# Projection of a layer chain on one Trainium2 core: turning the heads on VectorE, normalising out of PSUM, one root for two units

**Profile.** One profiled execution on the slowest core, in us unless ns is written; L12 is line 12 of the kernel. 1 busy time (PEld: TensorE's weight loads), 2 busy tenths in 40 slices (PEclk: granted clock), 3 DMA queues, 4 the chain that ended last, 5 costly groups with the idle time before them and its releaser, 6 DMA issues. The chain is left out here.

```text
span 2646.7 us, 56785 instructions
## 1 busy us (share of the span) xinstructions
PE 2444.7 (92%) x15904; PEld 2163.4 (82%) x15904; DVE 1839.6 (70%) x3953; ACT 1642.3 (62%) x4298; POOL 1376.4 (52%) x1482
## 2 busy tenths in 40 slices
PE   8999999996897999999989989889998799999998
PEld 7777777774887998999988989889998577777776
DVE  4499999996887887888878878788887522222222
ACT  4466666664786777888877877777787522222221
POOL 0499999997444444444434444444343344544443
PEclk9999999998999999999989999999999899999999
DMA  5233333333898777777777777777675733333332
GB/s 189 96 96 101 103 94 94 95 108 108 295 319 289 240 266 258 246 260 255 257 248 247 259 261 252 258 271 260 238 264 181 232 96 95 101 97 94 100 97 63
DMA packets 418709, 495.41 MB, mean 187 GB/s; under 512 B 35986, under 2 KB 339138, under 8 KB 416068
## 3 DMA queue, kind: packets, MB, share of 16 engines
q1 hardware_dynamic: 372868, 347.19, 40.2%
q0 software_dynamic: 45760, 147.31, 16.6%
HBM read 290.94 MB, written 88.08 MB: 143 GB/s over the span
## 5 line engine op out<-in xcount | busy, mean ns | idle before, releaser
L835 PE MATMUL banks<-a_probsT,a_v 128*128 128x128 f32 x4096 | 562.5, 282 | 120.1 <-ACT a_probsT L691 110.5
L835 PEld LDWEIGHTS banks<-a_probsT,a_v 128*128 128x128 f32 x4096 | 515.2, 197 | 128.1 <-issue 128.0
L737 DVE TENSOR_TENSOR a_kqlo<-a_kqraw,a_kqhi 128x672 fp32r<-128x672 f32 x512 | 437.5, 855 | 149.5 <-ACT a_kqhi L675 149.4
L675 ACT CAST a_kqhi<-a_kqraw 128x672 fp32r<-128x672 f32 x512 | 381.6, 746 | 181.5 <-DMA a_kqraw<-a_kcache 157.4
L747 DVE CUSTOM_DVE_ANT_0 a_scores<-banks,a_mask 128x544 f32<-128x544 f32 x512 | 368.2, 719 | 108.2 <-PE banks L796 87.8
L684 ACT ACTIVATE a_probs<-a_scores,a_nmax 128x544 f32<-128x544 f32 x512 | 387.4, 757 | 6.4 <-DVE a_nmax L747 3.8
L691 ACT COPY a_probsT<-banks 128x512 f32<-128x512 f32 x512 | 300.5, 587 | 118.5 <-PE banks L810 117.4
L794 PE MATMUL banks<-a_kqhi 128*128 128x272 f32 x1024 | 345.2, 337 | 28.0 <-DVE a_kqlo L737 28.0
L1045 POOL DMA_INDIRECT f_down<-in_down,f_down_now x192 | 217.1, 1131 | 244.9 <-PE banks L1226 199.5
L657 POOL DMA_INDIRECT a_v<-in_v_rows,a_vrow_now x256 | 282.2, 1102 | 114.4 <-issue 62.4
L441 PE MATMUL banks<-p_wh,p_xh 128*128 128x512 f32 x768 | 315.0, 410 | 7.6 <-DVE p_wl L343 7.4
(11 more groups left out here) (125 smaller groups left out, 5036.5 us busy)
## 6 DMA issues: line engine op xcount, KB each, us to landing
a_kqraw<-a_kcache SPq DMA_DIRECT2D x880, 128.0 KB
q_scratch<-p_rot_out SPq DMA_DIRECT2D x128, 256.0 KB, 2.3
a_kqraw<-q_scratch SPq DMA_DIRECT2D x64, 512.0 KB
o_scratch<-a_oT SPq DMA_DIRECT2D x128, 256.0 KB
f_o_raw<-o_scratch SPq DMA_DIRECT2D x128, 256.0 KB, 2.8
a_kqraw<-in_k_cacheT SPq DMA_DIRECT2D x144, 128.0 KB
p_wraw<-in_w_all SPq DMA_DIRECT2D x12, 1024.0 KB, 5.4
v_scratch<-p_vout SPq DMA_DIRECT2D x32, 256.0 KB, 2.0
```

Source lines behind the costliest of these rows:

```text
L675: act.copy(kqhi[:, n % RING, :].rearrange("d (j s) -> d j s", s=PSIZE), kqraw[:, par, :, n % HK, :])\
L737: dve.tensor_tensor(kqlo[:, n % RING, :].rearrange("d (j s) -> d j s", s=PSIZE), kqraw[:, par, :, n % HK, :], kqhi[:, n % RING, :].bitcast ...
L835: last = pe.matmul(ps[:, OUT_BANK + half, P * place:P * place + P], v[:, b_par, j, D * (n % HK):D * (n % HK) + D], probsT[:, par, j, :], s ...
```

**Old kernel.**

| what | value |
| --- | --- |
| time, median of 3 runs | 2652.79 us (2639.35 to 2660.49) |
| span of the profiled execution | 2646.7 us |
| busy: TensorE, VectorE, ScalarE, GpSimd | 92%, 70%, 62%, 52% of the span |
| units of k and q, first to last normalising multiply | 105.2 to 640.6 us of the span |
| 330 to 430 us: TensorE, VectorE, ScalarE, GpSimd busy | 98.31, 93.58, 66.29, 95.06 us of 100 |
| granted TensorE clock there | 1.00 of full speed |

**Task.**

```python
B, S, HID = 64, 32, 512; D, HQ, HK = 128, 32, 8; EPS = 1e-06
def _rmsnorm(t, w):
    var = jnp.mean(t * t, axis=-1, keepdims=True)
    return t * jax.lax.rsqrt(var + EPS) * w
def _rope(t, pos):
    ...
    t1, t2 = (t[..., :D // 2], t[..., D // 2:])
    return jnp.concatenate([t1 * cos - t2 * sin, t2 * cos + t1 * sin], axis=-1)
q = jnp.einsum('bsd,ed->bse', x, Wq).reshape(bsz, seqlen, HQ, D)
k = jnp.einsum('bsd,ed->bse', x, Wk).reshape(bsz, seqlen, HK, D)
v = jnp.einsum('bsd,ed->bse', x, Wv).reshape(bsz, seqlen, HK, D)
q = _rope(_rmsnorm(q, q_norm_w), pos)
k = _rope(_rmsnorm(k, k_norm_w), pos)
...
scores = jnp.einsum('bqhd,bkhd->bhqk', q, k_all) * SCALE
```

**Change tried.** In `project`, for k and q:

- ScalarE no longer copies the unit to SBUF first. It squares it in PSUM, and three units later scales each head by its inverse root mean square while copying it out of PSUM.
- The mean of squares moves from GpSimd to VectorE, and is made once for two units; GpSimd's power follows for the two at once.
- VectorE transposes the sum of the cosine and sine products in blocks of 32x32, straight into the tile that is stored. TensorE's transposes, their copies out of PSUM, and the normalising multiply go.
- The features of k and q are stored in the order of `D_ORDER`; the cached keys are laid out on the host in the same order, so that scores are unchanged.
- The matmuls go through eight banks instead of four, and a bank is free once the unit has been scaled out of it.

```diff
+DV = 32
+DB = D // DV
+D_ORDER = np.arange(D).reshape(DB, DV).T.reshape(D)
...
+        BANKS = 8
+        LAG = 3
+        STORE_LAG = 4
...
+            def invert_rms(pair, n):
+
+                g, par = TILES * (pair - 1) + n // 2, (n // 2) % 2
+                pool.wait_ge(mean_sq_ready, g + 1)
+                wait(pool, proj_ready, 2 * g - 2)
+                pool.tensor_tensor(rinv[:, par, :, :].rearrange("p u h -> p (u h)"), mean_sq[:, par, :],
+                                   minus_half[:, :], ALU.pow).then_inc(rinv_ready, 1)
+
+            def turn_by_sin(pair, n, side, first):
+
+                r, par, t = PAIR * (pair - 1) + n, n % 2, n % TILES
+                pool.wait_ge(proj_ready, r + 1)
+                wait(pool, rotated_ready, r - 1)
...
+                pool.tensor_tensor(by_sin[:, par, :, :].rearrange("p h (a c) -> p h a c", a=2), swapped,
...
             def body(pair, kind):
...
                 for n in range(PAIR):
...
+                    if kind > 0 and n % 2 == 1:
+                        invert_rms(pair, n)
+                    m = n - LAG
+                    if rot_kind(kind, m):
+                        turn_by_sin(pair, m, 0 if rot_kind(kind, m) == "k" else 1, kind == 1 and m == 0)
...
+            def square_sums(pair, n):
+
+                g, par = TILES * (pair - 1) + n // 2, (n // 2) % 2
+                act.wait_ge(mm_done, PAIR * pair + n + 1)
+                if n % 2 == 0:
+                    wait(act, mean_sq_ready, g - 1)
+                for h in range(HPC):
+                    last = act.activation(square[:, n % 4, h, :], ps[:, n % BANKS, D * h:D * h + D], ACT.Square,
+                                          accum_out=ss[:, par, n % 2, h:h + 1])
+                last.then_inc(ss_ready, 1)
+
+            def normalize(pair, n):
 
                 r, par = PAIR * (pair - 1) + n, n % 2
...
+                act.wait_ge(rinv_ready, TILES * (pair - 1) + n // 2 + 1)
+                wait(act, rotated_ready, r - 1)
+                for h in range(HPC):
+                    last = act.activation(proj[:, par, h, :], ps[:, n % BANKS, D * h:D * h + D], ACT.Copy,
+                                          scale=rinv[:, (n // 2) % 2, par, h:h + 1])
+                last.then_inc(proj_ready, 1)
...
+            def mean_squares(pair, n):
+
+                g, par = TILES * (pair - 1) + n // 2, (n // 2) % 2
+                dve.wait_ge(ss_ready, 2 * g + 2)
+                wait(dve, rinv_ready, g - 1)
+                dve.tensor_scalar(mean_sq[:, par, :], ss[:, par, :, :].rearrange("p u h -> p (u h)"), 1.0 / D, EPS,
+                                  ALU.mult, ALU.add).then_inc(mean_sq_ready, 1)
+
+            def rotate(pair, n, side):
+
+                r, par, t = PAIR * (pair - 1) + n, n % 2, n % TILES
+                dve.wait_ge(proj_ready, r + 1)
+                dve.tensor_tensor(by_cos[:, :, :], proj[:, par, :, :],
+                                  cos_w[:, side, t:t + 1, :].to_broadcast([P, HPC, D]), ALU.mult)\
+                   .then_inc(by_cos_ready, 1)
+                dve.wait_ge(by_cos_ready, r + 1)
+                dve.wait_ge(by_sin_ready, r + 1)
+                dve.tensor_tensor(rotated[:, :, :, :].rearrange("p k h c -> p h k c"),
+                                  by_cos[:, :, :].rearrange("p h (k c) -> p h k c", k=DB),
+                                  by_sin[:, par, :, :].rearrange("p h (k c) -> p h k c", k=DB), ALU.add)\
+                   .then_inc(rotated_ready, 1)
+                dve.wait_ge(rotated_ready, r + 1)
+                wait(dve, stored[par], 16 * (PAIR // 2 * (pair - 1) + n // 2))
+                dve.transpose(rot_out[:, par, :, :].rearrange("p k x -> p (k x)"),
+                              rotated[:, :, :, :].rearrange("p k h c -> p (k h c)")).then_inc(turned, 1)
+
             def body(pair, kind):
...
+                for n in range(PAIR):
+                    if kind > 0 and n % 2 == 1:
+                        mean_squares(pair, n)
+                    m = n - LAG
+                    if rot_kind(kind, m):
+                        rotate(pair, m, 0 if rot_kind(kind, m) == "k" else 1)
+                    if kind or n >= TILES:
+                        split_next(pair, n)
...
-            def turn(pair, n):
-                r, par = PAIR * (pair - 1) + n, n % 2
-                pe.wait_ge(normed_ready, r + 1)
-                wait(pe, rot_copied, r - 1)
-                for h in range(HPC):
-                    last = pe.transpose(ps[:, 4 + par, P * h:P * h + P], normed[:, par, h, :], ident[:, :])
-                last.then_inc(turned, 1)
...
-                        wait(pe, ss_ready, g - V_UNITS - 3)
+                        wait(pe, proj_ready, g - V_UNITS - BANKS + 1)
...
-        "k_cacheT": L0_cond_k_cache.transpose(3, 0, 2, 1),
+        "k_cacheT": L0_cond_k_cache.transpose(3, 0, 2, 1)[D_ORDER],
```

More of the change, by code:

```diff
@@ L96, in project @@
         wl = sb("wl", [P, 2, KT, CH], F32R)
-        ident = sb("ident", [P, P])
         pos_i = sb("pos_i", [P, TILES], I32)
@@ L109, in project @@
         proj = sb("proj", [P, 2, HPC, D])
[L110 to L114, removed]
+        square = sb("square", [P, 4, HPC, D])
+        ss = sb("ss", [P, 2, 2, HPC])
+        mean_sq = sb("mean_sq", [P, 2, 2 * HPC])
+        minus_half = sb("minus_half", [P, 2 * HPC])
+        rinv = sb("rinv", [P, 2, 2, HPC])
         by_cos = sb("by_cos", [P, HPC, D])
         by_sin = sb("by_sin", [P, 2, HPC, D])
-        rotated = sb("rotated", [P, HPC, D])
-        normed = sb("normed", [P, 2, HPC, D])
+        rotated = sb("rotated", [P, DB, HPC, DV])
         vout = sb("vout", [P, 2, CH])
-        rot_out = sb("rot_out", [P, 2, BPT, HPC, SEQ])
+        rot_out = sb("rot_out", [P, 2, DB, HPC * SEQ])
         consts_loaded = sem("consts_loaded")
@@ L129, in project @@
         w_lo_ready = sem("w_lo_ready")
-        ident_ready = sem("ident_ready")
         table_step = sem("table_step")
@@ L137, in project @@
         ss_ready = sem("ss_ready")
-        pool_step = sem("pool_step")
+        mean_sq_ready = sem("mean_sq_ready")
         by_sin_ready = sem("by_sin_ready")
+        exponent_ready = sem("exponent_ready")
         rinv_ready = sem("rinv_ready")
@@ L142, in project @@
         rotated_ready = sem("rotated_ready")
-        normed_ready = sem("normed_ready")
         turned = sem("turned")
-        rot_copied = sem("rot_copied")
         stored = [sem("stored0"), sem("stored1")]
@@ L153, in project @@
         N_ROT = (PAIRS - 1) * PAIR
-        LAG = 2
+        BANKS = 8
+        LAG = 3
+        STORE_LAG = 4
         block = ctx.enter_context(nc.Block())
@@ L196, in store @@
                     head = sp.snap(head)
-                wait(sp, rot_copied, r + 1)
+                wait(sp, turned, r + 1)
                 dst = scratch[kind][seqs, :, bass.ds(head, HPC), :]
-                sp.dma_start(dst.rearrange("b d h s -> d b (h s)"),
-                             rot_out[:, par, :, :, :].rearrange("d b h s -> d b (h s)")).then_inc(stored[par], 16)
+                sp.dma_start(dst.rearrange("b (c k) h s -> (b c) k (h s)", k=DB), rot_out[:, par, :, :])\
+                  .then_inc(stored[par], 16)
             def body(pair, kind):
@@ L213, in body @@
                           .then_inc(v_stored[n % 2], 16)
-                    m = n - LAG
+                    m = n - STORE_LAG
                     if rot_kind(kind, m):
@@ L218, in _ @@
             over_pairs(sp, body)
-            for m in range(-LAG, 0):
+            for m in range(-STORE_LAG, 0):
                 store(PAIRS, m, "q")
@@ L232, in _ @@
             pool.dma_start(norm_w[:, 1, :], a["q_norm"]).then_inc(consts_loaded, 16)
-            build_identity(pool, ident, ident_ready)
-            pool.memset(minus_half[:, :], -0.5).then_inc(pool_step, 1)
+            pool.memset(minus_half[:, :], -0.5).then_inc(exponent_ready, 1)
+            def invert_rms(pair, n):
[4 more added lines that the diff above has]
+                                   minus_half[:, :], ALU.pow).then_inc(rinv_ready, 1)
@@ new lines, in turn_by_sin @@
+            def turn_by_sin(pair, n, side, first):
+                r, par, t = PAIR * (pair - 1) + n, n % 2, n % TILES
+                pool.wait_ge(proj_ready, r + 1)
+                wait(pool, rotated_ready, r - 1)
+                if first:
+                    pool.wait_ge(table_step, TABLE_STEPS)
+                swapped = proj[:, par, :, :].rearrange("p h (a c) -> p h a c", a=2)[:, :, ::-1, :]
+                pool.tensor_tensor(by_sin[:, par, :, :].rearrange("p h (a c) -> p h a c", a=2), swapped,
+                                   sin_w[:, side, t:t + 1, :].rearrange("p o (a c) -> p o a c", a=2)
+                                   .to_broadcast([P, HPC, 2, D // 2]), ALU.mult).then_inc(by_sin_ready, 1)
@@ L236, in body @@
             def body(pair, kind):
-                if kind == 0:
-                    return
-                side = 0 if kind == 1 else 1
```

(51 more changed lines are left out.)

**Estimate beforehand.** A loop through VectorE and GpSimd was taken to bound the projection: 7.9 us per two units, 3.95 per unit, 0.58 more than before, times 160: 93 us. Forecast 2740 us, between 2670 and 2800.

**Effect.** New time over old: 1.0466, so slower.

The time went from 2649.38 us (median of 5 runs, 2637.81 to 2660.49) to 2768.0 us (median of 5, 2755.43 to 2787.12): a ratio of 1.0466, 95% interval 1.0418 to 1.0515. The change made the kernel 119 us slower. The profiled execution has a span of 2753.4 us.

The account below looks back on a forecast made before the run.

Parts of the forecast that it names:

- The direction: Whole kernel: slower by over 1%, chance 0.71; within 1% 0.13, faster by over 1% 0.16.
- a loop over two engines: Projection, VectorE and GpSimd: mean, power, sine products, sum and transpose wait on each other, 7.9 us per two units.
- the sum itself: Projection loop: listed times add to 7.9 us per two units, 0.58 us more per unit, times 160: 93 us.
- the second sine product: GpSimd in the projection: 1.38 us per two units, blocking VectorE, with a transpose hidden under it.
- splits and handovers: Projection loop: weight splits and handovers between engines, estimated at 0.7 us per two units.
- The power of double width: GpSimd in the projection: once per two units, between 1.33 and 2.14 us, say 1.75.
- The VectorE transpose: Projection: the added 32x32 transpose on VectorE, estimated at 0.6 us.
- The blocking: VectorE before: the 1.70 us normalising multiply stands blocked about 1 us by GpSimd's multiply by the sines on the same memory.
- The way to the faster side: Projection: power stays 1.33 us, sine products overlap VectorE, TensorE's 2.72 us sets pace; 104 us go, 2549 us; chance 0.16.
- The other stages: Stages outside the projection: they stay; the permuted feature order moves the same bytes.

**Why the prediction was right.**

The main cause of the 119 us is an order of instructions. In the changed kernel GpSimd's power for the next two units stands ahead of both sine products of the current two, and the mean it needs stands on VectorE behind the current rotation and transpose. That closes a ring through both engines, 8.29 us for two units where the kernel before needed 2 x 3.37 = 6.74. With the power moved behind the first sine product, and nothing else, the kernel took 2644.28 us, level with before (ratio 0.9992); with the mean moved one unit earlier as well, 2617.99 us, 0.9% faster than before.

Point by point:

- The direction, and the reason given for it, that mean, power, sine products, sum and transpose form a loop over two engines, held. A multiply in the power's place shortened that instruction by 1.43 us and two units by 1.41 us, so the power lies on the ring with all its length.
- The size was short: 2740 us was forecast (the sum itself gave 2746) and 2768.0 measured, inside the range of 2670 to 2800. The sum said 7.9 us for two units, and 8.29 were measured. The step that was mis-sized is the second sine product, taken to hide the first transpose. It came directly behind the first product and blocked the first sum instead, so that both transposes lie on the ring: 0.71 us more. By the durations after: power 1.92, two sine products 2.52, sum 0.69, transpose 0.71, cosine product 0.68, sum 0.69, transpose 0.71, mean 0.13: 8.05 us, and 0.24 for splits and handovers, which had been put at 0.7. The mean's 0.13 us had been left out of the sum. What was put too low comes to 1.12 us, what was put too high (splits and handovers, and the two sine products by 0.24) to 0.70, so that the total is off by only 0.4 us is partly luck.
- The power of double width was put at 1.75 us, between 1.33 and 2.14; it took 1.92, against 1.33 for half the width. One for two units does save GpSimd time (0.96 us per unit in place of 1.33, and the mean of 0.52 is gone), but GpSimd's time was not what ran short: it was busy for 53 of 100 us after the change. The VectorE transpose was put at 0.6 and took 0.71.
- The blocking was read rightly: the normalising multiply before took 1.72 us in the median and 0.69 at its shortest, and after the change it is the sum beside a sine product that takes 1.67 in place of 0.69. The Trainium skill, "SBUF — State Buffer", section "Who interferes with whom", states that a VectorE instruction with two inputs in SBUF contends with a GpSimd instruction that reads SBUF, and that one with at most one such input, outside the two-port modes, does not. By that rule the transpose should run freely beside a sine product, and the trace agrees: with the second sine product held back until the first sum was made, the transpose beside it took 0.71 us, as elsewhere.
- The way to the faster side, TensorE's 2.72 us a unit setting the pace, did not come about; even with the power moved later and the mean earlier a unit took 3.18 us, with VectorE busy for 250 of 270 us.
- The other stages stayed as they were, within the 35 us by which they scatter between executions.

**What to carry to other kernels.**

When an operation is made once for two units, look at where it stands in each engine's order: work for the next pair put ahead of work for the current pair, on two engines that feed each other, closes a ring whose length no busy share shows. Add up the ring with each wait in it before adding up the engines; if all engines are partly idle after a change and each names another as its releaser, walk the timeline around once. Then move the look-ahead work behind the work that others wait for: here that was worth 124 us, and no operation had to become faster.

**What the runs showed of the hardware.**

- GpSimd's power does not block VectorE as its sine product does. With the power moved later, a sum that ran wholly inside a 1.92 us power took 0.69 us, its usual time; beside a sine product the sum took 1.67. In the kernel before, too, a sum inside the 1.33 us power took 0.69. Both GpSimd instructions read two tiles from SBUF. The rule of the Trainium skill, "SBUF — State Buffer", section "Who interferes with whom", would have the sum wait for the power as well, if it held for every GpSimd instruction that reads SBUF; the measurement decides, and for these narrow powers (128x4 and 128x8) it does not.
- The holding up goes both ways. With the power moved later, a sine product that started just ahead of a cosine product on VectorE (407.20 and 407.23 us) took 1.80 us, where it took 1.28 after the change; the cosine product took its usual 0.65.
- The power is not a fixed cost: 1.33 us for four elements per partition, 1.92 for eight, while a multiply of eight took 0.49.
- TensorE's granted clock, 1.00 in the projection before, averaged 0.86 in it after (330 to 600 us), between its two levels, where TensorE stood waiting for banks and weight splits; with the power moved later and the mean earlier it averaged 0.94. As TensorE was waiting, no time of the loss is put down to it; no run tests that apart.
